# An attention and mixture-of-experts kernel: the output projection in three f16 products, and two groups of transposes moved

## The chip, the cores and the metric

The kernel runs on one core of a Trainium2 chip. The metric is the time of one execution on the device in microseconds (us). All times of the trace are from one profiled execution, counted from its first instruction.

## The reference

Sixteen batches of 256 tokens with 256 features go through one layer: normalisation, linear attention-like scores with 16 heads, output projection, residual, then a mixture of 64 experts with 6 chosen per token, and a shared expert. Cut to what matters:

```python
x1 = layernorm(x)
q, k, v = x1 @ Wq.T, x1 @ Wk.T, x1 @ Wv.T           # each split in 16 heads of 16
q, k = layernorm(q * gamma + beta), layernorm(k * gamma + beta)
a = where(causal, (q @ k.T / 4) ** 2, 0)
o = (a @ v) / (a.sum(-1) + 1e-5)
x = x + o @ Wo.T                                    # the output projection
x2 = layernorm(x)
x = x + experts(x2, top6(softmax(x2 @ gate_w.T))) + shared(x2)
```

## The kernel before

The kernel has two phases. The first (to about 365 us) goes through the sixteen batches in a software pipeline: body n works on several batches at once, each at its stage. Batch n+2 gets its first moments and normalisation, n+1 its x transposes and its projections to q, k and v, batch n its scores and values, n-1 its division, output projection and residual, n-2 the gating and the shared expert, and n-3 the tables of the routing. The second phase gathers the chosen rows per pair of experts, multiplies, combines and scatters the sums.

There is no scheduler. Each engine has a queue written by hand: a tuple ORDER of (stage offset, step) that `body` runs through, one for TensorE (line 707), ScalarE (909), GpSimd (1048) and VectorE (1352); SyncE issues the transfers (453). An engine works strictly in that order, and the steps wait for each other through semaphores that count batches. Bodies 4 to 11 are a loop; the others, and the tail for the last batches (`in_turn`, from lines 738, 927, 1068 and 1421), are written out. Body 9 is the one from 206.43 us to 226.33 us, counted from one run of x transposes to the next.

Matmul results of the small steps go to three banks of PSUM in rotation. The list USES (line 306) gives the order in which they are used, and the bank of a use is its index modulo 3; STAGE (308) tells the batch offset of each use. `bank_free` (line 352) makes a step wait until the step that had the bank before has been read: the semaphore of a use `x` is `x_read`, raised by whichever engine reads it last. The readers that matter here:

- `ontr` (transposes of the normalised attention rows, `normalised_transposes`, 580): read by ScalarE's `normalised_copy` (867).
- `var` (variances of q and k, 624): copied by ScalarE's `variance_copy` (872). Then TensorE's `variance_transposes` (590, use `vtr`), read by VectorE's `norms` (1169), which also feeds `invert_norms` (1177).
- `wo` (`output_projection`, 634): read by VectorE's `residual` (1213), followed by `moments2`, `variance2`, `eps2`, GpSimd's `rsqrt2` (1037), and VectorE's `normalise2` (1238), which writes `row`; TensorE's `x2_transposes` (585) take `row`, ScalarE's `x2_high` (877) and VectorE's `x2_low` (1246) read them.
- `v` (`project_v`, 614): read by VectorE's `weigh_v` (1181), which also needs `invert_norms`.
- `so0`, `so1` (`shared_down`, 661, one half each): read by VectorE's `add_shared` (1301).

A product in "three f16 products" (`split3`, line 518) takes both operands as a high and a low half in f16: high times high, low times high, high times low, summed in PSUM. Projections, gating and the shared expert already do so; the output projection multiplies in f32. GpSimd's `masks` (1021) zeroes the upper triangle of the squared scores, two heads at a time; `values` for a group waits for its mask, the last group's for mask 7, which stands behind `rsqrt2` in GpSimd's queue. In the second phase FLIGHT is the number of gathers that may be under way, and `o_s` a ring of buffers cut from tiles of the first phase.

```python
            i = USES.index(use)
            for back in range(1, 7):
                j = i - 3 * back
                prev = USES[j % 18]
...
                pe.wait_ge(sem(prev + "_read"), other + 1)
```

Of the kernel before, what the change touches and what calls it, by code (L numbers as in the profile page):

```python
# [28 lines left out]
P = 128  # L29
# [23 lines left out]
FLIGHT = 7  # L53
# [77 lines left out]
def block_kernel(nc, x, wq, wk, wv, wo, gamma, beta, wg, wgu, wdn, wsg, wsu, wsd, const, out):  # L131
    with ExitStack() as ctx:  # L132
        def sb(name, shape, dt=F32):
            return ctx.enter_context(nc.sbuf_tensor(name, shape, dt))
# [35 lines left out]
        wo_s = sb("wo_s", [P, 2, H])  # L170
# [33 lines left out]
        o_nt = sb("o_nt", [P, 2, T])  # L204
# [32 lines left out]
        hi_hot = sb("hi_hot", [P, 2, 8, 64], F16)  # L237
        lo_hot = sb("lo_hot", [P, 2, 8, 64], F16)
# [26 lines left out]
        def cut(tensor, *widths, dt=F32):  # L265

            ap = tensor[:]
            if len(ap.shape) > 2:
                names = "abcd"[:len(ap.shape) - 1]
                ap = ap.rearrange(f"p {' '.join(names)} -> p ({' '.join(names)})")  # L270
            ap = ap.bitcast(dt)
            ends = [sum(widths[:i + 1]) for i in range(len(widths))]
            assert ends[-1] <= ap.shape[1]
            return [ap[:, e - w:e] for w, e in zip(widths, ends)]
# [10 lines left out]
        o_s = cut(o_t, *4 * [H]) + [piece for t in (o_n, o_nt, k_sq, *y) for piece in cut(t, H, H)]  # L285
        o_s += [cut(t, H)[0] for t in (x_hi, x_lo)]
# [5 lines left out]
        def spot(k):  # L292
# [14 lines left out]
                "vtr", "v", "so0", "so1", "x2tr", "cmp"]  # L307
# [16 lines left out]
        FREED = {("pos", 12): ("vtr_read", 16), ("otr0", 14): ("cmp_read", 12), ("otr1", 14): ("x2tr_read", 14), ("gate", 13): ("pos_read", 13),  # L324
# [86 lines left out]
        def _(sp):  # L411
# [12 lines left out]
            sp.dma_start(wo_s[:], wo.rearrange("(c p) m -> p c m", p=P)).then_inc(sem("s_in"), 16)  # L424
# [92 lines left out]
        def _(pe):  # L517
# [116 lines left out]
            def output_projection(b, p):  # L634
                bank_free(pe, b, "wo")
                pe.wait_ge(sem("ontr_read"), b + 1)
                for t in range(2):
                    for c in range(2):
                        mm = pe.matmul(home("wo", b)[:, 256 * t:256 * t + 256], o_nt[:, c, 128 * t:128 * t + 128],  # L639
                                       wo_s[:, c, :], start=c == 0, stop=c == 1)  # L640
                mm.then_inc(sem("wo"), 1)
# [51 lines left out]
            def compact(b, p):  # L693
# [4 lines left out]
                for gr in range(4):  # L698
                    for t in range(2):
# [11 lines left out]
                     (1, variance_transposes), (0, scores, 3), (1, project_v), (0, values, 2), (-2, shared_down, 0),  # L711
                     (-2, shared_down, 1), (-1, x2_transposes), (0, values, 3), (-3, compact))
# [20 lines left out]
            pe.wait_ge(sem("s_in"), 16 * 5)  # L733
            body(Step(1, 1))
            pe.wait_ge(sem("s_ready"), 1)
            pe.wait_ge(sem("setup"), 10)
# [96 lines left out]
        def _(act):  # L833
# [33 lines left out]
            def normalised_copy(b, p):  # L867
                act.wait_ge(sem("ontr"), b + 1)
                need(act, sem("wo"), b)
                act.copy(flat(o_nt[:]), home("ontr", b)[:]).then_inc(sem("ontr_read"), 1)  # L870
# [29 lines left out]
            def gate_exp(b, p):  # L900
# [3 lines left out]
                for t in range(2):  # L904
# [7 lines left out]
                     (0, squares, 6), (0, squares, 7), (-1, x2_high), (0, out_copy, 1))  # L912
# [41 lines left out]
            def sum_copy(k):  # L954
                act.wait_ge(sem("combined"), k + 1)
                if k == 10:
                    act.wait_ge(sem("y_out"), 16 * NB)
                if k >= O_RING:
                    act.wait_ge(sem("added"), 16 * START[GROUP_OF[k - O_RING] + 1])
                act.copy(o_s[k % O_RING], SUM[k % 2]).then_inc(sem("sum_read"), 1)  # L960
# [25 lines left out]
        def _(pool):  # L986
# [27 lines left out]
            def split_down():  # L1014

                pool.wait_ge(sem("s_in"), 16 * 5)
                pool.tensor_copy(flat3(wd_hi[:]), flat3(wsd_s[:])).then_inc(sem("setup"), 1)
                pool.wait_ge(sem("setup"), 9)
                pool.tensor_tensor(flat3(wd_lo[:]), flat3(wsd_s[:]), flat3(wd_hi[:]), ALU.subtract).then_inc(sem("setup"), 1)
# [43 lines left out]
            for n in range(-2, 1):  # L1063
                body(Step(n, n % 2))
            digit_tables()
# [12 lines left out]
            pool.wait_ge(sem("setup"), 11)  # L1078
# [33 lines left out]
        def _(dve):  # L1112
# [91 lines left out]
            def divide(b, p):  # L1204
                dve.wait_ge(sem("rec"), b + 1)
                need(dve, sem("ontr"), b)
                for t in range(2):
                    o = home(f"otr{t}", b)[:].rearrange("p (h c) -> p h c", c=32)
                    r = rec[:, t, :].unsqueeze(2).to_broadcast([P, HEADS, D])
                    on = dve.tensor_tensor(o_n[:, t, :].rearrange("p (h d) -> p h d", d=D), o[:, :, 0:16], r, ALU.mult)  # L1210
                    on.then_inc(sem(f"otr{t}_read"), 1)

# [134 lines left out]
            def add_table(b, p):  # L1347
# [7 lines left out]
                     (-2, softmax_sum), (-3, short_digits), (-3, one_hots), (-2, weights), (-2, top8), (-1, residual),  # L1355
# [31 lines left out]
            def split(i):  # L1387
# [34 lines left out]
                    (12, digits), (12, short_digits), (12, gated), (12, one_hots), (13, softmax_sum), (13, weights), (13, top8), (13, keep6),  # L1422
# [3 lines left out]
                    (13, digits), (13, short_digits), (13, hidden_shared), (13, one_hots), (15, residual), (15, moments2), (15, variance2),  # L1426
# [90 lines left out]
```

## Time and profile before

| | |
|---|---|
| median of 3 runs | 493.56 us (491.3 to 493.81) |
| the profiled execution | 493.45 us |
| its span, first to last instruction | 491.5 us |
| busy: TensorE, VectorE, ScalarE, GpSimd | 424.5 us (86%), 342.8 (70%), 287.5 (59%), 213.4 (43%) |
| granted TensorE clock, mean | 0.964 |

The busy shares are means over phases with different limits, so a stage has to be looked at by itself. Records of matmuls overlap, since they are pipelined: the time of a group of them is read from its first start to the start of the next group, not from their durations. "PE" is TensorE, "DVE" VectorE, "ACT" ScalarE, "POOL" GpSimd. A bracket at the end of a row gives the idle time of the engine before it, and what released it.

### The profile page before, as it was taken

What the parts mean: (1) busy time and instruction counts of PE and PEld (TensorE: products, weight loads), DVE (VectorE), ACT (ScalarE), POOL (GpSimd) and SP (SyncE); (2) the same over time, 40 slices, a digit from 0 to 9 for tenths busy, and PEclk for the clock granted to TensorE, in tenths of its full rate; (3) what the DMA queues carried; (4) which work ended last, traced back from release to release, by engine and by line L of the source; (5) the groups of instructions that cost most, each with busy time, mean ns of one, the idle gap of its engine ahead of it and who ended that gap; (6) DMA issues with size and microseconds to landing.
All of it is one profiled execution on the core that took longest, in us unless ns stands there. A gap on an engine that the chain in (4) does not pass through costs nothing. (4 is left out here: it accounts for less than half of the span.)

```text
span 491.5 us, 13787 instructions
## 1 busy us (share of the span) xinstructions
PE 424.5 (86%) x4824; PEld 295.3 (60%) x4824; DVE 342.8 (70%) x1187; ACT 287.5 (59%) x712; POOL 213.4 (43%) x267
## 2 busy tenths in 40 slices
PE   0576889999999999999999999879646899999693
PEld 0254567767767677677676766546534476767462
DVE  3735466888888887888888888666874766666340
ACT  0336566768678777785787767765422455555241
POOL 3025235333423343244333443343107886878654
PEclk9999799999999999999999999999986899999888
DMA  6345065373362551633525448393516598963423
GB/s 181 118 130 171 24 198 164 126 252 120 104 187 93 158 168 50 219 107 112 171 93 174 142 157 258 103 293 114 159 38 198 185 308 226 302 121 54 76 20 33
DMA packets 76790, 72.58 MB, mean 148 GB/s; under 512 B 6872, under 2 KB 68296, under 8 KB 76744
## 3 DMA queue, kind: packets, MB, share of 16 engines
q1 hardware_dynamic: 70600, 64.25, 41.6%
q0 software_dynamic: 6144, 7.73, 8.5%
q8 instruction: 27, 0.44, 0.4%
q14 instruction: 19, 0.16, 0.1%
HBM read 47.29 MB, written 26.38 MB: 150 GB/s over the span
## 5 line engine op out<-in xcount | busy, mean ns | idle before, releaser
L1027 POOL TENSOR_SCALAR_AFFINE_SELECT a_sq<-a_sq 128x512 f32<-128x512 f32 x128 | 81.6, 648 | 177.0 <-ACT a_sq L839 176.2
L839 ACT ACTIVATE a_sq<-bank 128x384 f32<-128x384 f32 x256 | 107.3, 510 | 15.4 <-PE bank L538 15.0
L520 PE MATMUL bank<-x_hi,w_hi 128*128 128x256 f16 x128 | 37.6, 293 | 6.3 <-DVE x_lo L1160 2.8
L552 PE MATMUL bank<-a_sq,v_w 128*32 128x256 f32 x512 | 40.9, 391 | 0.8 <-POOL a_sq L1027 0.7
L521 PE MATMUL bank<-x_hi,w_lo 128*128 128x256 f16 x128 | 37.5, 293 | 0.0
L522 PE MATMUL bank<-x_lo,w_hi 128*128 128x256 f16 x128 | 37.4, 292 | 0.0
L639 PE MATMUL bank<-wo_s,o_nt 128*128 128x256 f32 x128 | 31.9, 392 | 0.0
L537 PE MATMUL bank<-q_st,k_st 64*128 64x128 f16 x256 | 26.2, 225 | 5.8 <-DMA k_st<-k_stack_d 2.1
L1479 DVE SCALAR_TENSOR_TENSOR k_hl<-q_sq,bank 128x96 f32<-128x96 f32 x32 | 8.2, 255 | 31.8 <-ACT q_sq L941 31.8
L538 PE MATMUL bank<-q_st,k_st 64*128 64x256 f16 x256 | 29.4, 276 | 0.0
L639 PEld LDWEIGHTS bank<-wo_s,o_nt 128*128 128x128 f32 x128 | 23.0, 189 | 8.5 <-issue 6.0
L1035 POOL TENSOR_TENSOR rs<-ve,mhalf 128x2 f32<-128x2 f32 x16 | 11.2, 697 | 38.3 <-DVE ve L1148 38.3
L880 ACT CAST x_hi<-bank 128x512 f16<-128x512 f32 x13 | 7.6, 586 | 34.3 <-PE bank L565 34.3
L1166 DVE SCALAR_TENSOR_TENSOR q_hl<-bank,b_c,q_hl 128x512 f16<-128x512 f32 x16 | 12.0, 751 | 20.9 <-ACT q_sq L865 20.9
L556 PE MATMUL bank<-a_sq,v_w 128*32 128x128 f32 x512 | 25.7, 273 | 0.0
L897 ACT ACTIVATE tok_hot<-lo_hot,token 128x512 f16<-128x512 f16 x31 | 21.3, 757 | 6.3 <-DVE lo_hot L1338 6.3
L556 PEld LDWEIGHTS bank<-a_sq,v_w 128*32 128x32 f32 x512 | 16.6, 110 | 11.0
L846 ACT COPY o_t<-bank 128x512 f32<-128x512 f32 x32 | 18.9, 589 | 7.2 <-PE bank L556 7.2
L577 PE MATMUL bank<-cst,o_t 128*128 128x128 f32 x128 | 21.4, 294 | 1.9 <-DVE x_lo L1160 1.9
L520 PE MATMUL bank<-wd_hi,hs_hi 128*128 128x256 f16 x64 | 18.7, 291 | 5.0 <-DVE hs_lo L1371 4.9
L1154 DVE TENSOR_SCALAR xn<-x_all,mv,rs 128x256 f32<-128x256 f32 (+1 forms) x32 | 19.6, 653 | 4.2 <-POOL rs L1035 4.2
L537 PEld LDWEIGHTS bank<-q_st,k_st 64*128 64x128 f16 x256 | 11.3, 94 | 18.3 <-issue 15.2
(287 smaller groups left out, 1360.9 us busy)
## 6 DMA issues: line engine op xcount, KB each, us to landing
k_stack_d<-k_hl SPq DMA_DIRECT2D x32, 256.0 KB, 2.5
q_st<-q_stack_d SPq DMA_DIRECT2D x32, 256.0 KB, 3.3
k_st<-k_stack_d SPq DMA_DIRECT2D x16, 512.0 KB, 4.7
w_gu<-in_wgu SPq DMA_DIRECT2D x16, 384.0 KB, 5.4
rows_d<-row SPq DMA_DIRECT2D x16, 320.0 KB, 2.6
x_all<-in_wgu SPq DMA_DIRECT2D x12, 384.0 KB, 4.5
x_all<-in_x SPq DMA_DIRECT2D x16, 256.0 KB, 4.8
q_stack_d<-q_hl SPq DMA_DIRECT2D x16, 256.0 KB, 2.1
```

Source lines behind the costliest of these rows:

```text
L520: pe.matmul(o, w[0], xx[0], start=first, stop=False)
L521: pe.matmul(o, w[1], xx[0], start=False, stop=False)
L522: return pe.matmul(o, w[0], xx[1], start=False, stop=last)
L537: pe.matmul(o[:, 0:128], kk[:, 128:256], qq[:, 128:256], start=True, stop=True, tile_position=(q, 0))
L538: mm = pe.matmul(o[:, 128:384], kk[:, 0:128], qq, start=True, stop=True, tile_position=(q, 0))
L552: pe.matmul(O_BANK[32 * j:32 * j + 32, c:c + 256], v_w[p][:, 0, h, :], a_sq[:, h % 8, 128:384], start=True, stop=False, tile_position=(0, ...
L556: mm = pe.matmul(O_BANK[32 * j:32 * j + 32, c + 128:c + 256], v_w[p][:, 1, h, :], a_sq[:, h % 8, 0:128], start=False, stop=True, tile_posi ...
L577: tr = pe.transpose(home(f"otr{t}", b)[:, 128 * g:128 * g + 128], o_t[:, g, 128 * t:128 * t + 128], ident)
L639: mm = pe.matmul(home("wo", b)[:, 256 * t:256 * t + 256], o_nt[:, c, 128 * t:128 * t + 128], wo_s[:, c, :], start=c == 0, stop=c == 1)
L839: sq = act.activation(a_sq[:, h % 8, :], S_BANK[h % 4][:, 0:384], ACT.Square)
L897: hot = act.activation(tok_hot[:, t, :, :], lo_hot[:, t, :, :], ACT.Identity, scale=token[:, t:t + 1])
L1027: m = pool.affine_select(out=a, in_=a, pattern=[[0, 2], [0, 2], [1, P]], compare_op=ALU.is_ge, fill=0.0, base=0, channel_multiplier=-1)
```

## The change

The output projection takes its operands as f16 halves. The weight is split once on GpSimd (`split_out`), from a buffer that shares its room with `hi_hot`; the normalised rows are split per batch, the high half by ScalarE's copy and the low half by a new VectorE step `normalised_low`, behind k's low half, which now raises `ontr_read`. On TensorE the variance transposes go behind the value projection, and the x2 transposes behind the last values; `v` and `vtr` change places in USES. ScalarE copies the last values before x2's high half. FLIGHT goes from 7 to 6, and the ring `o_s` is made up of other tiles, so its copy 8 rather than 10 waits for the last y. In the tail, `normalised_low` of batch 14 stands behind `short_digits` of 12 and ahead of `gated` of 12, that of batch 15 behind `digits` of 13. `split_down` waits for `setup` 11 instead of 9, and GpSimd's `later` for 13 instead of 11.

```diff
-FLIGHT = 7
+FLIGHT = 6
...
-        wo_s = sb("wo_s", [P, 2, H])
+        wo_hi = sb("wo_hi", [P, 2, H], F16)
+        wo_lo = sb("wo_lo", [P, 2, H], F16)
...
-        o_nt = sb("o_nt", [P, 2, T])
+        o_hi = sb("o_hi", [P, 2, T], F16)
+        o_lo = sb("o_lo", [P, 2, T], F16)
...
         hi_hot = sb("hi_hot", [P, 2, 8, 64], F16)
+        wo_s = hi_hot[:].rearrange("p t g e -> p (t g e)").bitcast(F32).rearrange("p (c m) -> p c m", c=2)
...
-        o_s = cut(o_t, *4 * [H]) + [piece for t in (o_n, o_nt, k_sq, *y) for piece in cut(t, H, H)]
-        o_s += [cut(t, H)[0] for t in (x_hi, x_lo)]
+        o_s = cut(o_t, *4 * [H]) + [piece for t in (o_n, k_sq, *y) for piece in cut(t, H, H)]
+        o_s += [cut(t, H)[0] for t in (o_hi, o_lo, x_hi, x_lo)]
...
         USES = ["xtr", "pos", "sg", "otr0", "otr1", "su", "q", "k", "gate", "ontr", "var", "wo",
-                "vtr", "v", "so0", "so1", "x2tr", "cmp"]
+                "v", "vtr", "so0", "so1", "x2tr", "cmp"]
...
-        FREED = {("pos", 12): ("vtr_read", 16), ("otr0", 14): ("cmp_read", 12), ("otr1", 14): ("x2tr_read", 14), ("gate", 13): ("pos_read", 13),
+        FREED = {("pos", 12): ("v_read", 16), ("otr0", 14): ("cmp_read", 12), ("otr1", 14): ("x2tr_read", 14), ("gate", 13): ("pos_read", 13),
...
                 for t in range(2):
                     for c in range(2):
-                        mm = pe.matmul(home("wo", b)[:, 256 * t:256 * t + 256], o_nt[:, c, 128 * t:128 * t + 128],
-                                       wo_s[:, c, :], start=c == 0, stop=c == 1)
+                        tok = slice(128 * t, 128 * t + 128)
+                        mm = split3(home("wo", b)[:, 256 * t:256 * t + 256], (o_hi[:, c, tok], o_lo[:, c, tok]),
+                                    (wo_hi[:, c, :], wo_lo[:, c, :]), c == 0, c == 1)
...
                      (-1, normalised_transposes), (0, values, 1), (0, scores, 2), (1, variances), (-1, output_projection),
-                     (1, variance_transposes), (0, scores, 3), (1, project_v), (0, values, 2), (-2, shared_down, 0),
-                     (-2, shared_down, 1), (-1, x2_transposes), (0, values, 3), (-3, compact))
+                     (0, scores, 3), (1, project_v), (1, variance_transposes), (0, values, 2), (-2, shared_down, 0),
+                     (-2, shared_down, 1), (0, values, 3), (-1, x2_transposes), (-3, compact))
...
             body(Step(0, 0))
-            pe.wait_ge(sem("s_in"), 16 * 5)
+            pe.wait_ge(sem("setup"), 10)
             body(Step(1, 1))
             pe.wait_ge(sem("s_ready"), 1)
-            pe.wait_ge(sem("setup"), 10)
+            pe.wait_ge(sem("setup"), 12)
...
-                act.copy(flat(o_nt[:]), home("ontr", b)[:]).then_inc(sem("ontr_read"), 1)
+                act.copy(flat(o_hi[:]), home("ontr", b)[:]).then_inc(sem("o_hi"), 1)
...
-                     (0, squares, 6), (0, squares, 7), (-1, x2_high), (0, out_copy, 1))
+                     (0, squares, 6), (0, squares, 7), (0, out_copy, 1), (-1, x2_high))
...
-                if k == 10:
+                if k == 8:
                     act.wait_ge(sem("y_out"), 16 * NB)
...
+            def split_out():
+
+                pool.wait_ge(sem("s_in"), 16 * 5)
+                pool.tensor_copy(flat3(wo_hi[:]), flat3(wo_s)).then_inc(sem("setup"), 1)
                 pool.wait_ge(sem("setup"), 9)
-                pool.tensor_tensor(flat3(wd_lo[:]), flat3(wsd_s[:]), flat3(wd_hi[:]), ALU.subtract).then_inc(sem("setup"), 1)
+                pool.tensor_tensor(flat3(wo_lo[:]), flat3(wo_s), flat3(wo_hi[:]), ALU.subtract).then_inc(sem("setup"), 1)
...
+            split_out()
             digit_tables()
             split_down()
...
+            def normalised_low(b, p):
+                dve.wait_ge(sem("o_hi"), b + 1)
+                dve.tensor_tensor(flat(o_lo[:]), home("ontr", b)[:], flat(o_hi[:]), ALU.subtract).then_inc(sem("ontr_read"), 1)
...
                      (1, low, "q", q_hl), (-3, add_before), (-2, negative_max), (-3, digits), (1, low, "k", k_hl),
-                     (-2, softmax_sum), (-3, short_digits), (-3, one_hots), (-2, weights), (-2, top8), (-1, residual),
+                     (-1, normalised_low), (-2, softmax_sum), (-3, short_digits), (-3, one_hots), (-2, weights), (-2, top8), (-1, residual),
                      (1, norms), (-1, moments2), (-1, variance2), (-1, eps2), (-2, keep6), (1, invert_norms), (1, weigh_v),
```


## Rows read from the trace of the kernel before

**Rows 1.** Windows of a turn: us, busy PE, PEld, DVE, ACT, POOL; clock, DMA, GB/s.
```profile
206.43:226.33 19.90, 19.60 (x256) 13.86 (x252) 16.64 (x58) 14.83 (x35) 7.31 (x11) 1.00 0.43 138
```
**Rows 2.** Timeline of TensorE, body 9: start us, us, engine, line, operation [idle before].
```profile
217.85 1.99 PE L639 MATMUL bank<-wo_s,o_nt 128*128 128x256 f32 x8
219.77 0.41 PE L594 MATMUL bank<-cst,var_t 128*128 128x128 f32 x2
220.12 0.23 PE L537 MATMUL bank<-q_st,k_st 64*128 64x128 f16 x2
...
220.56 0.28 PE L520 MATMUL bank<-w_hi,x_hi 128*128 128x256 f16 x1
...
221.97 0.64 PE L552 MATMUL bank<-a_sq,v_w 128*32 128x256 f32 x8
...
222.76 0.28 PE L520 MATMUL bank<-wd_hi,hs_hi 128*128 128x256 f16 x1
...
224.39 0.63 PE L565 MATMUL bank<-cst,row 128*128 128x128 f32 x4
...
226.33 0.65 PE L565 MATMUL bank<-cst,xn 128*128 128x128 f32 x4 [0.15 <-issue]
...
227.51 0.27 PE L520 MATMUL bank<-x_hi,s_hi 128*128 128x256 f16 x1
```
**Rows 3.** Timeline of VectorE in body 9 (columns as in rows 2).
```profile
216.57 0.15 DVE L1268 RECIPROCAL grec<-gsum 128x2 f32<-128x2 f32 x1
...
220.01 0.69 DVE L1217 TENSOR_TENSOR x_all<-x_all,bank 128x512 f32 x1 [0.80 <-PE bank L639]
220.62 0.28 DVE L1174 TENSOR_SCALAR qk_var<-bank 128x32 f32<-128x32 f32 x2
...
222.85 0.75 DVE L1189 TENSOR_TENSOR v_w<-bank,k_rec 128x256 f32<-128x256 f32 x2
223.52 0.72 DVE L1243 TENSOR_SCALAR row<-x_all,mv,rs 128x256 f32 x2
```
**Rows 4.** Timelines of ScalarE and GpSimd in body 9.
```profile
216.32 0.58 ACT L870 COPY o_nt<-bank 128x512 f32<-128x512 f32 x1
...
222.49 0.69 POOL L1040 TENSOR_TENSOR rs<-ve,mhalf 128x2 f32<-128x2 f32 x1
223.13 0.64 POOL L1027 TENSOR_SCALAR_AFFINE_SELECT a_sq<-a_sq 128x512 f32<-128x512 f32 x1
```
**Rows 5.** Timelines of TensorE and VectorE in body 0: variance transposes and norms.
```profile
42.07 0.41 PE L594 MATMUL bank<-cst,var_t 128*128 128x128 f32 x2 [1.02 <-ACT var_t L875]
...
42.52 0.29 DVE L1174 TENSOR_SCALAR qk_var<-bank 128x32 f32<-128x32 f32 x2 [2.16 <-PE bank L594]
```
**Rows 6.** Timeline of TensorE in body 12: the x2 transposes.
```profile
284.48 0.63 PE L565 MATMUL bank<-cst,row 128*128 128x128 f32 x4 [0.97 <-DVE row L1243]
```
**Rows 7.** Timelines of ScalarE and VectorE in the tail, around batch 14's output projection.
```profile
332.76 0.59 ACT L870 COPY o_nt<-bank 128x512 f32<-128x512 f32 x1 [0.88 <-PE bank L565]
...
331.92 0.56 DVE L1253 SCALAR_TENSOR_TENSOR t<-th,bank 128x384 f32<-128x384 f32 x1 [1.01 <-ACT th L885]
...
337.13 0.69 DVE L1217 TENSOR_TENSOR x_all<-x_all,bank 128x512 f32<-128x512 f32 x1 [1.16 <-PE bank L639]
```
**Rows 8.** Timelines of TensorE and GpSimd at start-up; the gathers' line (L1088).
```profile
48.43 0.23 PE L537 MATMUL bank<-q_st,k_st 64*128 64x128 f16 x2 [1.79 <-issue]
...
50.12 1.04 PE L577 MATMUL bank<-cst,o_t 128*128 128x128 f32 x4 [1.18 <-DVE x_lo L1160]
...
46.77 2.35 POOL L1019 TENSOR_TENSOR wd_lo<-wsd_s,wd_hi 128x768 f16<-128x768 f32 x1
...
DMA to landing us min/median/max: 2.8/3.6/7.2
```
**Rows 9.** Windows of a slow stretch (columns of rows 1), and TensorE's timeline late on.
```profile
50.12:56.60 6.48, 5.37 (x28) 3.53 (x29) 3.41 (x12) 1.97 (x5) 2.86 (x5) 0.51 0.00 0
...
352.41 0.63 PE L565 MATMUL bank<-cst,row 128*128 128x128 f32 x4 [1.78 <-DVE row L1243]
```

More of the change, by code:

```diff
@@ L423, in _ @@
             sp.dma_start(x_all[:, 4:6, :], x_d[2]).then_inc(sem("x_in"), 16)
-            sp.dma_start(wo_s[:], wo.rearrange("(c p) m -> p c m", p=P)).then_inc(sem("s_in"), 16)
+            sp.dma_start(wo_s, wo.rearrange("(c p) m -> p c m", p=P)).then_inc(sem("s_in"), 16)
             for i, (w, m) in enumerate(((wsg, 192), (wsu, 192), (wg, 64))):
@@ L1017, in split_down @@
                 pool.tensor_copy(flat3(wd_hi[:]), flat3(wsd_s[:])).then_inc(sem("setup"), 1)
+                pool.wait_ge(sem("setup"), 11)
+                pool.tensor_tensor(flat3(wd_lo[:]), flat3(wsd_s[:]), flat3(wd_hi[:]), ALU.subtract).then_inc(sem("setup"), 1)
+            def split_out():
+                pool.wait_ge(sem("s_in"), 16 * 5)
+                pool.tensor_copy(flat3(wo_hi[:]), flat3(wo_s)).then_inc(sem("setup"), 1)
                 pool.wait_ge(sem("setup"), 9)
-                pool.tensor_tensor(flat3(wd_lo[:]), flat3(wsd_s[:]), flat3(wd_hi[:]), ALU.subtract).then_inc(sem("setup"), 1)
+                pool.tensor_tensor(flat3(wo_lo[:]), flat3(wo_s), flat3(wo_hi[:]), ALU.subtract).then_inc(sem("setup"), 1)
             def masks(b, p, pair):
@@ L1077, in _ @@
             pool.memset(later, 1.0).then_inc(sem("setup"), 1)
-            pool.wait_ge(sem("setup"), 11)
+            pool.wait_ge(sem("setup"), 13)
             pool.tensor_copy(later[:, 0:64], cst[:, C_LATER:C_LATER + 64]).then_inc(sem("later"), 1)
@@ L1421, in _ @@
             in_turn((12, positions), (14, denominators), (14, invert_denominators), (14, divide), (12, add_before), (13, negative_max),
-                    (12, digits), (12, short_digits), (12, gated), (12, one_hots), (13, softmax_sum), (13, weights), (13, top8), (13, keep6),
+                    (12, digits), (12, short_digits), (14, normalised_low), (12, gated), (12, one_hots), (13, softmax_sum), (13, weights), (13, top8), (13, keep6),
                     (12, hidden_shared), (13, mark_chosen), (13, choice), (14, residual), (14, moments2), (14, variance2), (14, eps2),
@@ L1425, in _ @@
             in_turn((15, denominators), (15, invert_denominators), (15, divide), (14, x2_low), (13, gated), (13, positions), (13, add_before),
-                    (13, digits), (13, short_digits), (13, hidden_shared), (13, one_hots), (15, residual), (15, moments2), (15, variance2),
+                    (13, digits), (15, normalised_low), (13, short_digits), (13, hidden_shared), (13, one_hots), (15, residual), (15, moments2), (15, variance2),
                     (15, eps2), (14, negative_max), (15, normalise2), (14, softmax_sum), (14, top8), (14, keep6), (14, mark_chosen), (14, choice),
```

## The prediction

> **What bounds the kernel now.** I read the page first. It gives TensorE the largest busy share, which alone doesn't say that it is the bound. So I took one turn of the pipeline (body 9, from one batch's x transposes at 206.43 to the next one's at 226.33) and asked for its windows: TensorE is busy for 19.60 of 19.90 us at granted clock 1.00, VectorE for 16.64 [rows 1]. The timeline of TensorE in that turn [rows 2] is a chain of starts: output projection 217.85, variance transposes 219.77, last scores 220.12, value projection 220.56, third values 221.97, shared down projection 222.76 (twelve products), x2 transposes 224.39 and behind them last values and compaction, x transposes 226.33. So TensorE sets the pace with next to no gap, and the other engines have only slack: what counts is whether the change gives TensorE a wait. The timelines of VectorE [rows 3] and of ScalarE and GpSimd [rows 4] in the same turn tell how much slack each has.
>
> **The output projection.** Four f32 products (eight records) take 219.77 - 217.85 = 1.92 us. Twelve f16 products of the same tile are what the value projection is now: 221.97 - 220.56 = 1.41 us [rows 2]. That saves 0.51 us of TensorE a turn. It may start in time only if the new low half is ready. ScalarE's copy of the normalised transposes ends at 216.32 + 0.58 = 216.90 [rows 4]; VectorE has reached that place of its queue at 216.57. The new subtraction is of the residual's size and kind (0.69 us, the last 0.08 beside the next instruction, as between weigh_v and row), so it runs from 216.95 to 217.64. From the end of row (223.52 + 0.72 = 224.24) to TensorE's 224.39 were 0.15 us [rows 2, 3], so the product could start at 217.79, against 217.85 now. I cost the wait at nothing, but the cover is 0.06 us; it could be up to 0.3 us a turn. Queued behind the subtraction stand the softmax reciprocal, digits, one-hots, weights and top 8. They come 0.38 (idle) + 0.61 = 0.99 us later, and VectorE's idle time ahead of the residual is 0.80: the residual starts at 220.20, not 220.01, though its product is ready at some 219.4. The 0.51 us saved don't reach VectorE.
>
> **The variance transposes behind the value projection.** Their new start is 217.85 + 1.41 + 0.44 + 1.41 = 221.11 (0.44 is the step from last scores to value projection). Where VectorE stood waiting for these transposes, its norms began 0.45 us after they did (42.07 and 42.52) [rows 5]. So norms starts at 221.56, not 220.62: 0.94 us later. This is a new wait at the head of VectorE's queue, and behind it stand, in the written order, moments, variance and epsilon of the residual, the reciprocals, weigh_v and normalise2. So all of these shift by 0.94: weigh_v ends at 224.54 (222.85 + 0.75 = 223.60 now), row at 225.18.
>
> **The swapped banks.** With v before vtr in USES, the first of the three banks goes to v, and the second half of the shared down projection (so1) takes that bank next. Its wait was for norms (vtr_read) and becomes one for weigh_v (v_read) of the same turn. TensorE would like to start so1 at 221.11 + 0.35 + 0.79 + 0.66 = 222.91 (variance transposes, third values, half of the twelve products). It may start at 224.54 + 0.15 = 224.69: 1.78 us idle. From there 0.66 for six products and 0.09 of change to f32: last values at 225.44. GpSimd's mask for them stands behind its rsqrt2, at 222.49 now [rows 4], which waits for epsilon: 222.49 + 0.94 + 0.64 + 0.64 = 224.71, in time. The x2 transposes, moved behind the last values, start at 226.23, when row (225.18) has long been there: their gap of 0.3 us goes, but inside the idle time. Last values, x2 transposes and compaction cost in the other order what they do now (226.33 - 224.39 = 1.94): the next x transposes start at 227.38 against 226.33, **1.05 us later**.
>
> In the next turn, x2's halves follow the later x2 transposes: these end at 226.8, ScalarE 0.6, VectorE 0.7 and the hand-overs give some 228.2; the shared up projection that needs them comes 1.18 us after the x transposes (226.33 to 227.51) [rows 2], at 228.56. Covered by 0.3 us. ScalarE's copy of the last values goes ahead of x2's high half, as on TensorE: nothing. No DMA issue moves; SyncE's queue keeps its order.
>
> **The sum.** so1 and a value projection meet in bodies 2 to 13. Eleven at 1.05 give 11.6 us; body 12 already waits 0.97 us for row ahead of its x2 transposes [rows 6], and has some 0.3 to lose. Bodies 1 and 14 have no shared down projection; there the mask binds: last values at 224.71 + 0.15, in body 9's numbers, against 224.39 for the same three steps: 0.5 each. The tail: for batch 14, VectorE has the new subtraction ahead of the gating work, but ScalarE's copy ends only at 332.76 + 0.59 = 333.35 [rows 7]. The work from 331.92 to 335.97 (337.13 less 1.16 idle) starts at 334.0 and ends at 338.1: the residual comes 1.0 us later than 337.13. For batch 15 it is 0.6 us more of VectorE and no wait. Both residuals lead to the last routing, and so to the gathers: 1.6 us.
>
> Start-up: two more GpSimd pieces in front of the existing split. The split's subtraction took 2.35 us for 768 columns, from 46.77; one of 512 makes 1.57, and its cast under 1. TensorE now has to wait for them before body 1, until some 47.5; its first scores there come at 48.43 anyhow, after 1.79 us idle, and it then waits 1.18 us for x_lo [rows 8]. Batch 0's last steps run earlier in the new order, which may take a part of that wait; VectorE beside the longer GpSimd work may add to it. Between 1.2 us of gain and 0.9 of loss I take 0.4 of gain.
>
> FLIGHT 6: gathers landed 2.8 to 7.2 us after issue [rows 8], and six in flight at some 1.2 us apiece are 7: nothing, at most 1 us. The copy of sum 8 rather than 10 waits for the last y, on which the first scatter waits already: nothing.
>
> 11.6 + 0.3 + 0.5 + 0.5 + 1.6 - 0.4 = 14.1 us. The profiled execution took 493.45 us (span 491.5), the median of the runs is 493.56: the same for this purpose. Forecast **507.6 us**. About 0.5% (2.5 us) is what a measurement of this kernel can tell from no change.
>
> **Rivals.**
> (a) TensorE stays the bound: weigh_v comes in time. Then each turn loses 0.51 and the 0.3 of the gap, 14 turns 11.4 us: 482. This needs weigh_v to end by 222.76, and it ends at 223.60 today, with its input earlier. For it speaks only that VectorE has 3 us of slack in the turn; 7%.
> (b) VectorE's chain shrinks when it starts late, by 0.8 to 1.2 us a turn, so that loss and gain near each other: 491 to 499. Against it: from residual to row the rows follow each other without a wait for another engine. 6%, two thirds of it within 0.5%.
> (c) The idle 1.8 us a turn pulls the clock down. In body 1, after 1.79 and 1.18 us idle, 50.12 to 56.60 ran at 0.51, the 1.2 GHz level; 6.5 us at half clock lose 3.2, 12 turns 39: 547. Against it: after 1.78 us idle at 352.41 [rows 9] the full level stayed. 3%. The Trainium skill (TensorE: Matmul & The Clock Gate, A second HAM failure mode: psum-queue depth-cycling) tells of a kernel whose short idle stretches between groups of products made the clock swing between its levels; the drop in body 1 agrees, the later row doesn't.
> (d) The f16 products take as long as the f32 ones: 0.5 us more a turn, 515. The value projection's rows speak against it; 2%.
>
> **Numbers.** The forecast's case has 82%. Its bounds: 0.8 to 1.3 us a turn (a shorter hand-over; a late output projection), 9.5 to 15.5 over the twelve turns; tail 0 to 2; start -1.2 to 0.9; gathers 0 to 1; bodies 1 and 14 together 0.5 to 1.6. Not all err together: 502.5 to 512.5, which holds nearly all of that case, and so some 8 in 10 of all. Faster by over 0.5%: 0.07 (a). Within: 0.04 (of b). Slower: 0.82 + 0.02 + 0.03 + 0.02 = 0.89.
>
> **What would show it.** A turn of some 20.9 us, with TensorE idle for 1.5 to 2 us ahead of the second half of the shared down projection, released by VectorE's weigh_v (v_w); twelve f16 products in about 1.4 us for the output; VectorE idle ahead of norms until the variance transposes; no wait ahead of the x2 transposes. If the idle stretch is there but the turn isn't longer, the sum behind so1 is wrong; if there is no idle stretch, my reading of who has to read the bank is, and (a) holds.

## The result, and the profile after

The changed kernel takes 506.0 us in the median of four runs (505.67 to 509.35), the kernel before 493.43 beside it: ratio 1.0279, 95% interval 1.0235 to 1.0323. The profiled execution took 509.35 us with a span of 507.3; it is the longest of the four.

The windows of the same turn, body 9, columns as in [rows 1]:

```profile
215.14:235.94 20.80, 19.35 (x261) 13.52 (x256) 17.27 (x57) 14.98 (x35) 7.55 (x11) 1.00 0.42 134
```

The turn is 20.80 us long where it was 19.90, at the same granted clock, and TensorE is busy for 0.25 us less of it. Its timeline in that turn, columns as in [rows 2]:

```profile
225.81 0.23 PE L540 MATMUL bank<-q_st,k_st 64*128 64x128 f16 x2
...
226.82 0.28 PE L523 MATMUL bank<-wo_hi,o_hi 128*128 128x256 f16 x1
...
228.24 0.23 PE L540 MATMUL bank<-q_st,k_st 64*128 64x128 f16 x2
...
228.68 0.28 PE L523 MATMUL bank<-w_hi,x_hi 128*128 128x256 f16 x1
...
230.00 0.38 PE L597 MATMUL bank<-cst,var_t 128*128 128x128 f32 x2
230.31 0.64 PE L555 MATMUL bank<-a_sq,v_w 128*32 128x256 f32 x8
...
231.10 0.28 PE L523 MATMUL bank<-wd_hi,hs_hi 128*128 128x256 f16 x1
...
233.18 0.28 PE L523 MATMUL bank<-wd_hi,hs_hi 128*128 128x256 f16 x1 [1.25 <-DVE v_w L1201]
...
233.94 0.64 PE L555 MATMUL bank<-a_sq,v_w 128*32 128x256 f32 x8
...
234.73 0.66 PE L568 MATMUL bank<-cst,row 128*128 128x128 f32 x4
...
235.94 0.65 PE L568 MATMUL bank<-cst,xn 128*128 128x128 f32 x4 [0.18 <-issue]
```

The third scores (225.81) are the last step in the old order, so I count from them and call that time S; before, S was 216.85 and the turn ended at S + 9.48. The f16 output projection takes 228.24 - 226.82 = 1.42 us. Then the shared down projection stops in its middle: the bracket at 233.18 says that TensorE stood idle for 1.25 us until VectorE's v_w at line 1201, `weigh_v`. The turn ends at S + 10.13. The list of waits of TensorE from 95 to 310 us (in total, times, longest) has next to nothing else:

```profile
PE bank L523 <- DVE v_w L1201: 12.4, 10, 1.3
PE bank L568 <- issue: 0.5, 3, 0.2
```

VectorE in the same turn answers to [rows 3], GpSimd to [rows 4]:

```profile
225.91 0.69 DVE L1227 TENSOR_TENSOR o_lo<-bank,o_hi 128x512 f16<-128x512 f32 x1 [0.29 <-ACT o_hi L874]
...
227.50 1.12 DVE L1354 TENSOR_TENSOR lo_hot<-pos_d,dig_lo 128x1024 f16<-128x1024 int16 x1
...
229.52 0.66 DVE L1233 TENSOR_TENSOR x_all<-x_all,bank 128x512 f32 x1
230.42 0.29 DVE L1186 TENSOR_SCALAR qk_var<-bank 128x32 f32<-128x32 f32 x2 [0.23 <-PE bank L597]
...
231.75 0.17 DVE L1252 TENSOR_SCALAR ve<-mv 128x2 f32<-128x2 f32 x1
...
232.38 0.75 DVE L1201 TENSOR_TENSOR v_w<-bank,k_rec 128x256 f32<-128x256 f32 x2
```

And GpSimd's, in the same turn:

```profile
227.21 0.88 POOL L1038 TENSOR_SCALAR_AFFINE_SELECT a_sq<-a_sq 128x512 f32<-128x512 f32 x1 [3.94 <-ACT a_sq L843]
...
232.00 0.69 POOL L1051 TENSOR_TENSOR rs<-ve,mhalf 128x2 f32<-128x2 f32 x1 [0.48 <-DVE ve L1252]
232.65 0.64 POOL L1038 TENSOR_SCALAR_AFFINE_SELECT a_sq<-a_sq 128x512 f32<-128x512 f32 x1
```

Norms wait for the variance transposes, but for 0.23 us only: the residual ahead of them has itself moved from S + 3.16 to S + 3.71 and has no idle time before it any more. `weigh_v` ends at S + 7.32, where it ended at S + 6.75.

The epsilon behind them (`ve`) takes 0.17 us, where it took 0.46. In the kernel before it ran beside a GpSimd mask, and ended as the mask did:

```profile
221.94 0.46 DVE L1236 TENSOR_SCALAR ve<-mv 128x2 f32<-128x2 f32 x1
221.74 0.64 POOL L1027 TENSOR_SCALAR_AFFINE_SELECT a_sq<-a_sq 128x512 f32<-128x512 f32 x1 [1.61 <-ACT a_sq L839]
```

In the changed kernel that mask is over at 231.52, before the epsilon starts at 231.75:

```profile
230.88 0.64 POOL L1038 TENSOR_SCALAR_AFFINE_SELECT a_sq<-a_sq 128x512 f32<-128x512 f32 x1 [1.75 <-ACT a_sq L843]
```

The turn is 0.65 us longer behind S and 0.25 us ahead of it. That second piece is in the start of the turn:

```profile
215.14 0.66 PE L568 MATMUL bank<-cst,xn 128*128 128x128 f32 x4
...
216.24 0.20 PE L691 MATMUL bank<-before,one_b 128*128 128x64 bf16 x1
...
216.56 0.28 PE L523 MATMUL bank<-x_hi,s_hi 128*128 128x256 f16 x1
```

VectorE's at the same time:

```profile
215.49 0.69 DVE L1264 TENSOR_TENSOR x_lo<-bank,x_hi 128x512 f16<-128x512 f32 x1 [0.80 <-ACT x_hi L884]
216.10 0.41 DVE L1366 TENSOR_TENSOR table<-table,bank 128x256 f32<-128x256 f32 x1
```

The first of these fences is TensorE's timeline, with the positions (L691) between the x transposes and the shared up projection. x2's low half ends at 216.18, and only then do the positions start: their bank is the one that the x2 transposes had. They come 1.10 us after the x transposes, where they came after 1.02, so this is only 0.08 us of the loss. The shared up projection follows 1.42 us after the x transposes, where it was 1.18 [rows 2]. Its first half takes the bank of the compaction, which VectorE reads in the step behind the low half, `add_table` (the last line): that ends at 216.51, and the projection starts at 216.56. So the late low half holds TensorE through two banks.

Body 9 is one of the turns that lost most. In bodies 6, 8 and 10 the x transposes start some 0.2 us later behind the compaction, in both kernels, the halves are in time, and the turn grows from 19.7 to 20.3 us only.

Where the time went by stages, from the starts of the x transposes and of the first gather in three traces:

| us | before | after | after, once more |
|---|---|---|---|
| up to body 1 | 45.99 | 47.20 | 46.10 |
| body 1 | 23.02 | 24.14 | 23.14 |
| bodies 2 to 13 | 236.81 | 246.43 | 246.50 |
| batch 14's transposes to the first gather | 62.96 | 68.03 | 67.95 |
| from there to the end of the span | 122.7 | 121.5 | 121.6 |

The loss is in two places: 9.6 us in the twelve turns and 5.0 in body 14 and the tail. The first execution lost another 2.3 us up to body 2, the other one 0.2.

### The profile page after: what moved, and what is told of

It reads as the page before. It is cut to its first block and busy times, and to the rows that moved or that the text cites. A ratio compares the mean times of both kernels' runs of the same rounds, so it can differ in the third digit from the quotient of the medians.

```text
span 507.3 us, 13933 instructions
## 1 busy us (share of the span) xinstructions
PE 425.4 (84%) x4888; PEld 293.8 (58%) x4888; DVE 354.1 (70%) x1203; ACT 288.6 (57%) x712; POOL 218.5 (43%) x269
## 5 line engine op out<-in xcount | busy, mean ns | idle before, releaser
L1038 POOL TENSOR_SCALAR_AFFINE_SELECT a_sq<-a_sq 128x512 f32<-128x512 f32 x128 | 84.1, 668 | 175.5 <-ACT a_sq L843 174.7
L541 PE MATMUL bank<-q_st,k_st 64*128 64x256 f16 x256 | 30.5, 282 | 0.0
L540 PEld LDWEIGHTS bank<-q_st,k_st 64*128 64x128 f16 x256 | 11.9, 95 | 19.6 <-issue 15.0
L523 PEld LDWEIGHTS bank<-wd_hi,hs_hi 128*128 128x128 f16 x64 | 6.5, 102 | 28.3 <-DVE v_w L1201 18.1
L568 PE MATMUL bank<-cst,xn 128*128 128x128 f32 x64 | 11.7, 312 | 13.1 <-DMA cst<-in_const 10.6
L894 ACT CAST hs_hi<-hs 128x384 f16<-128x384 f32 x16 | 8.2, 512 | 23.0 <-DVE hs L1275 18.1
```

The lines of the kernel that those rows point to most:

```text
L523: pe.matmul(o, w[0], xx[0], start=first, stop=False)
L540: pe.matmul(o[:, 0:128], kk[:, 128:256], qq[:, 128:256], start=True, stop=True, tile_position=(q, 0))
L541: mm = pe.matmul(o[:, 128:384], kk[:, 0:128], qq, start=True, stop=True, tile_position=(q, 0))
L1038: m = pool.affine_select(out=a, in_=a, pattern=[[0, 2], [0, 2], [1, P]], compare_op=ALU.is_ge, fill=0.0, base=0, channel_multiplier=-1)
```

## The experiments

Each edit is against the changed kernel where nothing else is said. Ratios are to the kernel before, run beside it.

**The changed kernel once more.**

> The changed kernel once more, as the measure for the others. Both theories: 505 to 507 us, turns of 20.3 to 20.8 us from one x transposes to the next in bodies 4 to 11, with TensorE idle for 1.2 us or more until VectorE's v_w ahead of the second half of the shared down projection. The first profile of it had a lower mean clock (0.935) than its other runs (0.944 to 0.947); this one should show a span of some 504 us.

507.02 us (504.06 to 509.27), ratio 1.0279 (1.021 to 1.0349); its stages are the table's last column. What differs from the first execution is the start, 1.1 us up to body 1 and 1.0 us in it: body 1 had granted clock 0.75 there, 0.81 here and 0.85 before, and the stretch from 30 to 40 us 0.56 there and 1.00 here and before.

**The banks as before.** The three places that give the banks their order are put back, everything else stays.

```diff
-                "v", "vtr", "so0", "so1", "x2tr", "cmp"]
+                "vtr", "v", "so0", "so1", "x2tr", "cmp"]
...
-        FREED = {("pos", 12): ("v_read", 16),
+        FREED = {("pos", 12): ("vtr_read", 16),
```

> Only USES (and FREED) as before: vtr ahead of v, so the second half of the shared down projection waits for norms and no longer for weigh_v; the order of work stays the changed one. Theory A (the swapped bank holds TensorE until weigh_v, and the later norms delay the last mask on top of it): the idle time ahead of the second half goes, a wait of about 1 us for mask 7 shows ahead of the last values; turns shorten by 0.4 to 0.6 us, in all 499 to 502 us. Rival B (the bank does nothing of its own, everything comes from norms being late, so the wait only moves to the mask): within 1 us of the changed kernel, 505 to 507. Rival C (the bank is all of it): 490 to 494.

498.61 us (498.0 to 499.98), ratio 1.0117 (1.0063 to 1.0171): 8.4 us less than the changed kernel. TensorE's list of waits from 95 to 310 us:

```profile
PE bank L555 <- POOL a_sq L1038: 8.1, 11, 0.8
PE bank L568 <- DVE row L1259: 0.6, 1, 0.6
```

Just under the 499 to 502 of theory A. The wait for v_w is gone. The next one stands behind it: the last values now wait for GpSimd's last mask, queued behind its `rsqrt2`, which waits for VectorE's epsilon. Bodies 2 to 13 take 239.9 us against 246.5. So the swapped bank is what holds TensorE, but undoing it uncovers that VectorE's queue is late for the mask too.

**Norms behind epsilon.** With v's bank still swapped, VectorE does not stand waiting for the variance transposes but does the residual's moments first.

```diff
-                     (1, norms), (-1, moments2), (-1, variance2), (-1, eps2), (-2, keep6),
+                     (-1, moments2), (-1, variance2), (-1, eps2), (1, norms), (-2, keep6),
```

> Only VectorE's order changed: norms stands behind moments2, variance2 and eps2 and no longer ahead of them, so these don't wait for the variance transposes. The banks stay swapped. Theory A: epsilon and mask 7 come some 1 us earlier, weigh_v ends some 1 us earlier, and TensorE waits for it only 0.2 to 0.6 us: turns of 19.6 to 20.0 us, in all 491 to 497. Rival B: the same, 491 to 497. Rival C (the bank is all of it, the order of norms doesn't matter): 503 to 507. Rival D (VectorE is simply too loaded with one more subtraction): 503 to 507.

501.84 us (498.12 to 504.14), ratio 1.0154 (1.009 to 1.0218). The wait stays:

```profile
PE bank L523 <- DVE v_w L1201: 11.3, 10, 1.2
```

VectorE has no idle time from the low half on, yet `weigh_v` ends at S + 7.22, 0.10 earlier than in the changed kernel. Bodies 2 to 13 take 244.5 us, 2.0 less; another 2 us are behind the first gather, a stage that no run here explains (see below). The expected 491 to 497 us missed: what makes `weigh_v` late is no longer the wait for the variance transposes, but the work in the queue. One subtraction of 0.61 us, 0.29 of waiting for its operand, and `lo_hot`, 0.43 longer than it was, come to more than the 0.80 us of idle time that VectorE had ahead of the residual [rows 3].

**Both.** The two edits together.

> Banks as before and norms behind eps2 together; the f16 products and both moves of transposes stay. Theory A: no wait for v_w and none for the mask; TensorE keeps the 0.51 us of the products and the 0.3 us ahead of the x2 transposes, less 0.2 us that the changed kernel's next turn waits for x2's low half: turns of 19.1 to 19.4 us, in all 484 to 489, faster than both. Rival D (VectorE too loaded): no faster than the kernel before, 492 or more.

493.29 us (489.47 to 496.28), ratio 1.0007 (0.9966 to 1.0047): as fast as before, not faster, and outside the 484 to 489 expected. TensorE's wait for the mask is down to 3.5 us, 0.4 at most, and bodies 2 to 13 take 235.9 us against 236.8. The first gather still comes at 372.1, against 368.8: start and tail are late.

**The two moves and the swapped banks alone**, in the kernel before, with the f32 output projection and no low half.

```diff
-                     (1, variance_transposes), (0, scores, 3), (1, project_v), (0, values, 2), (-2, shared_down, 0),
-                     (-2, shared_down, 1), (-1, x2_transposes), (0, values, 3), (-3, compact))
+                     (0, scores, 3), (1, project_v), (1, variance_transposes), (0, values, 2), (-2, shared_down, 0),
+                     (-2, shared_down, 1), (0, values, 3), (-1, x2_transposes), (-3, compact))
```

> The kernel before with the two moves of transposes and the swapped banks, but the output projection in f32 as it was: no low half on VectorE. Theory A as amended (the second half of the shared down projection waits for weigh_v, whose lateness comes in the changed kernel from the whole of VectorE's queue, the subtraction among it, and not from norms waiting): here norms must wait for the transposes longer (the f32 product puts them 0.51 us later), from 5.1 us behind the third scores on, and weigh_v ends some 7.8 us behind them: turns of 20.7 to 21.1 us, 505 to 510. Rival (without the subtraction VectorE is early enough): turns of 19.9 to 20.3, 493 to 499.

512.76 us (509.13 to 513.66), ratio 1.0397 (1.0343 to 1.0451), above the 505 to 510 expected, and the same wait:

```profile
PE bank L520 <- DVE v_w L1189: 12.4, 10, 1.3
```

The moves and the swap make the wait by themselves, without the low half: there `weigh_v` ends at S + 7.81, since the transposes come behind a longer output projection. This and "Norms behind epsilon" say together that two chains lead to `weigh_v`, through the variance transposes and through VectorE's queue, and that in the changed kernel they end within 0.1 us of each other. From this run to the changed kernel the output projection becomes f16, with its split weight, its low half, FLIGHT 6 and the other ring. That is worth some 6 us with these moves (1.2% between the ratios), and bodies 2 to 13, which FLIGHT and the ring don't touch, are 6.1 us shorter (252.5 against 246.4).

**Norms ahead again.** The variance transposes go back ahead of the last scores, with the old banks; the f16 projection, the low half and the moved x2 transposes stay.

```diff
-                     (0, scores, 3), (1, project_v), (1, variance_transposes), (0, values, 2), (-2, shared_down, 0),
+                     (1, variance_transposes), (0, scores, 3), (1, project_v), (0, values, 2), (-2, shared_down, 0),
```

> The changed kernel with the variance transposes back ahead of the last scores and USES as before; f16 products, the low half and the move of the x2 transposes stay; VectorE's order is the changed one, norms ahead of the moments. Theory (the whole loss outside the bank is VectorE's queue, not the place of the variance transposes): norms doesn't wait, TensorE waits some 0.3 us for the variances' copy and 0.3 for mask 7: turns of 19.5 to 20.0, 493 to 496, as with both undone. Rival (the place of the transposes matters by itself): under 491.

493.08 us (491.36 to 495.61), ratio 1.0017 (0.9989 to 1.0046). In the loop TensorE waits for ScalarE instead:

```profile
PE bank L597 <- ACT var_t L879: 4.8, 11, 0.4
```

That is what the move was good for: the f16 output projection is 0.5 us shorter, so the transposes behind it come before their operand, ScalarE's copy of the variances, is ready. 0.4 us of the 0.5 saved a turn go there.

**Room on VectorE.** Old banks, norms behind epsilon, the expert weights, top 8 and keep6 behind `weigh_v`, and GpSimd's `rsqrt2` ahead of mask 6.

```diff
-                     (-3, one_hots), (-2, weights), (-2, top8), (-1, residual),
-                     (1, norms), (-1, moments2), (-1, variance2), (-1, eps2), (-2, keep6), (1, invert_norms), (1, weigh_v),
+                     (-3, one_hots), (-1, residual),
+                     (-1, moments2), (-1, variance2), (-1, eps2), (1, norms), (1, invert_norms), (1, weigh_v), (-2, weights), (-2, top8), (-2, keep6),
```

> Banks as before, norms behind eps2, and room made on VectorE and GpSimd: weights and top8 (1.0 us) go behind weigh_v, and rsqrt2 goes ahead of mask 6. In the kernel with both undone VectorE ran without a hole from the subtraction to weigh_v, and mask 7 held TensorE 0.4 us a turn. Theory: the residual starts 0.9 us earlier, the mask's wait goes, turns of 19.0 to 19.4 us, in all 3 to 6 us less than with both undone (493.3): 487 to 490. Rival (ScalarE's squares set mask 7, not epsilon): turns of 19.4 to 19.9 as with both undone, 492 to 494.

496.88 us (493.47 to 498.75), ratio 1.0084 (1.0054 to 1.0113). `weigh_v` ends at S + 6.28 and the wait for the mask is gone, but `normalise2` now stands behind the postponed steps, and the x2 transposes wait for it:

```profile
PE bank L568 <- DVE row L1259: 6.9, 11, 1.0
```

A miss: the postponed work has only moved the place of the wait.

**The ends alone.** Both edits undone as above. TensorE waits for the split weight not before body 1 but at batch 0's output projection, its first use, and the tail's low half of batch 14 stands behind the one-hots of 12.

```diff
-            pe.wait_ge(sem("setup"), 10)
...
+                if isinstance(b, int) and b == 0:
+                    pe.wait_ge(sem("setup"), 10)
...
-                    (12, digits), (12, short_digits), (14, normalised_low), (12, gated), (12, one_hots), (13, softmax_sum),
+                    (12, digits), (12, short_digits), (12, gated), (12, one_hots), (14, normalised_low), (13, softmax_sum),
```

> As with both undone, and the two ends mended: TensorE waits for the split weight only at batch 0's output projection, and in the tail batch 14's subtraction stands behind the one-hots instead of ahead of the gating work. With both undone, the x transposes of body 1 came at 47.66 against 45.99 in the kernel before, and the first gather 66.4 us behind body 14's against 63.0, after VectorE had stood 2.47 us waiting for the high half. Theory: 1 to 1.5 us less at the start unless it ends at the same transfer, 1.5 to 2.5 us in the tail: 489.5 to 491.5. Rival (the tail's loss comes from TensorE at its low clock, which stays): within 1 us of 493.

490.37 us (486.7 to 493.12), ratio 0.9964 (0.9937 to 0.999). From batch 14's x transposes to the first gather it is 63.9 us against 66.4 with both undone alone. Body 1 starts at 45.07 against 47.66, and TensorE's idle 0.90 us there for the split weight is gone; but two executions of one kernel, the changed one, already differ by 1.1 us at body 1 and 2.1 at body 2, and with room on VectorE body 2 starts at 66.8 without this edit and at 66.9 with it. So the gain is shown for the tail only. The tail's wait that this removes, on VectorE, in the trace of the changed kernel:

```profile
346.55 0.69 DVE L1227 TENSOR_TENSOR o_lo<-bank,o_hi 128x512 f16<-128x512 f32 x1 [2.47 <-ACT o_hi L874]
347.15 0.55 DVE L1269 SCALAR_TENSOR_TENSOR t<-th,bank 128x384 f32<-128x384 f32 x1
```

2.47 us idle at the head of the queue, with the gating and the one-hots of batch 12 behind it.

**Room and ends together.**

> Room on VectorE and both ends mended together. If the two gains add up: 484 to 487, faster than the kernel before by 1.1 to 1.8%. Rival: they share one cause, 488 to 490.

494.14 us (491.29 to 496.43), ratio 1.0027 (0.9999 to 1.0056): a miss, for the reason of the room on VectorE.

**Row first.** As the last, with `normalise2` right behind `weigh_v` and the postponed steps behind that.

> As the kernel with room and both ends mended, but normalise2 stands right behind weigh_v, and weights, top8 and keep6 behind it. In the run with room on VectorE, weigh_v came 1.1 us earlier and the mask's wait was gone, but I had put these three ahead of normalise2, and TensorE waited 0.6 us a turn for row ahead of the x2 transposes. Theory: that wait goes, turns of 19.0 to 19.5 us, in all 486 to 489, the fastest so far. Rival (another step of VectorE is late then, the choice or x2's low half in the next turn): turns of 19.5 to 19.9, 490 to 493.

490.77 us (488.18 to 493.94), ratio 0.9965 (0.9935 to 0.9994): no better than the ends alone. The compaction in TensorE's timeline names the next step that is late:

```profile
204.77 0.44 PE L707 MATMUL bank<-tok_hot,hi_hot 128*64 128x64 f16 x16 [0.35 <-DVE y L1322]
```

**Sums first.** The postponed steps behind the two halves of `add_shared` as well, which write y.

> The kernel of r9_row_first with one more move in VectorE's order: weights, top 8 and keep6 stand behind the two halves of add_shared instead of ahead of them. In the turn of r9_row_first TensorE's only recorded wait was 0.35 us ahead of the compaction, for y, which add_shared writes: 7 of them, 2.4 us in the bodies 4 to 12. Theory (that wait is what holds the turn, in every body of the loop): the wait goes, and each of eleven turns gains 0.3 us: 3.3 us less than r9_row_first's 490.8, so 486.5 to 488.5, and turns of 19.2 to 19.5 us against its 19.5 to 19.9. Rival (top 8 and the marking of the chosen come too late for the choice and for GpSimd or TensorE behind it, or the next wait stands close behind this one): the turns stay within 0.1 us of r9_row_first's and the time is 490 to 492.

493.76 us (492.35 to 498.31), ratio 1.0045 (1.0015 to 1.0075). The wait for y is gone, and one for x2's low half, now behind all of these, has come (5.1 us, ten times, 0.7 at most). The rival had the mechanism, the next wait close behind, but not the time: this is above its 490 to 492.

**FLIGHT 6 alone**, in the kernel before.

> The kernel before with FLIGHT 6 alone. Theory: gathers land within 7.2 us and six of them take 7.5 to issue: no difference, 0 to 1 us. Rival: the seventh in flight was needed and the tail's loss of the changed kernel lies here: 2 us or more.

493.15 us (491.3 to 495.32), ratio 1.0017 (0.9994 to 1.0041): no difference.

## Why the prediction was right, and where not

Forecast 507.6 us, range 502.5 to 512.5, slower at 0.89; measured 506.0, and 507.0 in a second set of runs. The mechanism is the one foreseen, and shown by the banks as before: the second half of the shared down projection inherits the bank of v and waits for `weigh_v`. But the sum came out near the truth because terms that were too large and too small made up for each other: 2.3 us too much for bodies 2 to 13, 3 us too little for body 14 and the tail. That the total is right to 1.6 us is luck in that part.

- **The output projection.** 1.42 us (forecast 1.41), covered as said. The start of the queue behind the low half came 0.99 us later, as worked out. The residual came 0.55 us later, not 0.19: `lo_hot` took 1.12 us, where I had carried over the old durations.
- **"All of these shift by 0.94."** This step is mis-sized. Norms start at S + 4.61 (forecast S + 4.71), but the epsilon behind them took 0.17 us, not the 0.46 of the trace before, and `weigh_v` ends 0.57 later. I took the whole chain from norms on as rigid; it gave back 0.3, as much as the epsilon took less when it no longer stood beside a mask of GpSimd. Norms behind epsilon shows that removing the wait for the transposes gains 0.1 only, because the residual's lateness had grown up to it. Rival (b) had a chain shrinking by 0.8 to 1.2 us; it was a third of that at most.
- **The swapped banks.** 1.25 us of idle time, not 1.78, and 0.65 us behind S, not 1.05. The idle time lies below the 1.5 to 2 us that were named as the sign. Of the difference 0.37 us is the earlier `weigh_v`, and 0.10 the hand-over to TensorE, 0.05 us (233.13 to 233.18) where the sum had 0.15.
- **x2's halves, "covered by 0.3 us".** This step failed. I took the shared up projection, 1.18 us after the x transposes, for the first step that needs the halves. But the positions ahead of it take the bank of the x2 transposes, and so wait for the same read, and the projection itself takes the bank of the compaction, whose reader `add_table` stands behind the low half in VectorE's queue. The low half ends 1.04 us after the x transposes (216.18 - 215.14; forecast 0.82), and the positions came there at 1.02 in the trace before. It costs 0.24 us in body 9 and as much in six other turns, nothing in bodies 6, 8 and 10, and 0.7 and 0.5 in bodies 2 and 3: 2.9 us in all. With the term before, 20.80 us in body 9 against 20.95, and 9.6 us over bodies 2 to 13 against 11.9, just above the lower bound of 9.5.
- **Body 12** stayed at 20.5 us, for 0.3 more forecast.
- **Start and body 1.** 0.2 us in one execution, 2.3 in the other (forecast 0.1). Two waits stand in both:

```profile
28.54 1.11 PE L568 MATMUL bank<-cst,xn 128*128 128x128 f32 x4 [1.00 <-DVE v_w L1201]
...
47.20 0.66 PE L568 MATMUL bank<-cst,xn 128*128 128x128 f32 x4 [0.91 <-POOL wo_lo L1030]
```

  The first is the swapped bank again, and the sum didn't have it: before there is a shared down projection, the x transposes take the bank of v. It is absent with the banks as before. The second is the split weight, which I had covered by later idle time. How much of the two is covered differs, and that the executions differ by 1.0 us in body 1 goes with the clock there (0.75 and 0.81).
- **The tail.** This is the worst term: 2.1 us forecast with body 14, 5.0 measured, outside its bounds. Counted from batch 14's x transposes to VectorE's `slot_tok`, which the first gather reads, it is 62.5 us before, 66.4 after, 64.8 with the banks as before, 64.5 with both undone and 62.1 with the ends mended. So 1.6 us go with the bank and 2.4 with the place of the low half of 14. With the banks as before that low half starts where I had it (27.58 us behind the x transposes), and the residual comes 1.2 us later for 1.0 forecast. In the changed kernel both come another 1.2 us later, since TensorE falls to its lower clock level ahead of them (see below); the sum has nothing for that. The last 1.1 us lie between `slot_tok` and the first gather. Before:

```profile
368.29 0.19 DVE L1449 TENSOR_TENSOR slot_tok<-tab_u,tab_t 128x32 uint32<-128x32 f32 x1
368.78 1.20 POOL L1088 DMA_INDIRECT q_st<-rows_d,slot_tok  x1 [2.90 <-DVE slot_tok L1449]
```

  After:

```profile
384.19 0.19 DVE L1465 TENSOR_TENSOR slot_tok<-tab_u,tab_t 128x32 uint32<-128x32 f32 x1
385.80 1.50 POOL L1100 DMA_INDIRECT q_st<-rows_d,slot_tok  x1 [4.02 <-issue]
```

  From the end of the one to the start of the other it is 0.30 us in the three traces with the f32 projection and 1.3 to 1.7 in all with the f16 one. The profile names no releaser, so what holds the gather there stays open.
- **FLIGHT 6** at nothing: shown. Rivals (a) and (d) fell by the idle stretch and the 1.42 us. Of rival (c): the loop ran at granted clock 1.00 with 1.25 us idle in each turn, so the clock did not cost what (c) says; it did cost 1.2 us in the tail, see below.
- The stage from the first gather on is 1.2 us shorter after only because the gather itself is held: from `slot_tok` on it is 123.2 us before and 123.1 after. Over the runs it is 121.2 to 123.2 us there with the f16 projection and 123.1 to 124.7 with f32 weights. No run takes apart why; FLIGHT is not it (123.1 with FLIGHT 6 alone). This stays open.

## What to carry to other kernels

A rotation of buffers is a hidden dependency: when two uses change places, ask for each use three places on who reads the buffer now, and when that reader comes in its engine's queue; here two names in a list cost 8.4 us of 500, 6.6 of them in the twelve turns. A step put at the head of a queue costs its own time, its wait, and what the shifted instructions behind it collide with; where it is moved by one, list the next two or three waits, since each one mended uncovered another. Saved time on the engine that sets the pace has to be paid out in starts: in six orders the 0.5 us of the f16 product went to six different waits (v_w, the mask, ScalarE's variances, row, y, x2's low half), and the best kernel is 0.4% faster than before (0.1 to 0.6%).

## What the runs showed of the hardware

**VectorE beside GpSimd.** The same instruction `lo_hot`, 1024 16-bit elements a partition, took 0.69 us before, when GpSimd's mask began just as it ended, and 1.12 beside one that took 0.88 instead of 0.66. The two were moved onto each other by the 0.99 us that the low half adds to the queue. The epsilon went the other way: 0.46 us beside a mask before, 0.17 without one after. In "row first" it is `row` that stands beside two masks, here in VectorE's timeline:

```profile
222.13 1.05 DVE L1260 TENSOR_SCALAR row<-x_all,mv,rs 128x256 f32 x2
223.11 0.40 DVE L1298 TENSOR_SCALAR row<-ex,grec 128x64 f32<-128x64 f32 x2
```

GpSimd's masks there:

```profile
221.49 1.23 POOL L1039 TENSOR_SCALAR_AFFINE_SELECT a_sq<-a_sq 128x512 f32<-128x512 f32 x2
```

It takes 1.05 us where it took 0.72 [rows 3], while the expert weights, which had a mask beside them at 0.78 us, fall to 0.40. The Trainium skill (GPSIMD Engine Reference, 1. Specifications) says that GpSimd's interfaces to SBUF are "Shared with VectorE (contention with DVE instructions in a 2-port perf mode or with two SBUF inputs)". The traces agree for these pairs; which mode the instructions ran in no run shows.

**The clock at the ends.** Windows from batch 14's x transposes to the first gather (granted clock third from the end), with a short one inside it, in the changed kernel:

```profile
317.77:385.80 68.03, 48.57 (x661) 34.41 (x655) 49.48 (x175) 33.89 (x81) 16.98 (x30) 0.88 0.43 131
...
336.00:338.00 2.00, 2.00 (x30) 1.29 (x24) 0.44 (x4) 0.86 (x2) 0.00 (x0) 0.50 0.82 209
```

The same stretch in the kernel before:
```profile
305.82:368.78 62.96, 45.82 (x649) 32.91 (x643) 45.89 (x168) 33.87 (x81) 16.86 (x29) 0.96 0.47 144
```

And with the ends mended:
```profile
302.90:366.81 63.91, 44.47 (x661) 31.99 (x655) 49.95 (x176) 33.74 (x81) 16.86 (x29) 0.95 0.47 145
```

In the changed kernel the mean falls from 0.96 to 0.88 of 2.4 GHz, and inside it the two microseconds from 336 ran at 0.50, the 1.2 GHz level. TensorE is busy there for 2.75 us more than before although the output projection got cheaper. So a wait near the ends, where TensorE idles anyway, was followed by a lower clock, while one of 1.25 us in the middle of each loop turn was not.

The stretch just ahead of the fall is an idle one of 2.11 us until GpSimd's mask, ahead of body 14's last values. It does not bring the clock down by itself: with the banks as before it stands at the same place, as long, and the two microseconds behind it, 18 us after batch 14's x transposes, ran at 1.00:

```profile
328.71:330.71 2.00, 2.00 (x49) 1.35 (x37) 0.94 (x7) 1.39 (x3) 0.16 (x1) 1.00 1.02 268
```

From the last values to the attention transposes TensorE takes 4.11 us there and 5.30 in the changed kernel. The clock fell at this place in both executions of the changed kernel and in "the two moves and the swapped banks alone", and stayed with the banks as before and with norms behind epsilon. Which of the earlier waits makes the difference no run here tells apart.
